# All low halves of the output projection's inputs on VectorE

## The diff under test

VectorE forms the low half of every block, in the order of the blocks; GpSimd has no work left in the drain, and TensorE waits on VectorE's semaphore alone.

```diff
@@ gpsimd, after the last unit
-            for n in range(B * BLOCKS):
-                if by_pool(n):
-                    pool.wait_ge(a_hi, n + 1)
-                    high, low = RING[n % len(RING)]
-                    nc.gpsimd.tensor_tensor(low, source(n), high.bitcast(F32), ALU.subtract).then_inc(g_lo, 1)
@@ vector
             def split_low(n):
-                if not by_pool(n):
-                    dve.wait_ge(a_hi, n + 1)
-                    high, low = RING[n % len(RING)]
-                    nc.vector.tensor_tensor(low, source(n), high.bitcast(F32), ALU.subtract).then_inc(v_lo, 1)
+                dve.wait_ge(a_hi, n + 1)
+                high, low = RING[n % len(RING)]
+                nc.vector.tensor_tensor(low, source(n), high.bitcast(F32), ALU.subtract).then_inc(v_lo, 1)
@@ tensor, output_block
-                if by_pool(n):
-                    pe.wait_ge(g_lo, n // 4 + 1)
-                else:
-                    pe.wait_ge(v_lo, n + 1 - (n + 1) // 4)
+                pe.wait_ge(v_lo, n + 1)
                 mm(dst, wh, low, start=False, stop=r == BLOCKS - 1).then_inc(s_used, 1)
```

More of the change, by code:

```diff
@@ L170, in attention_and_experts @@
         a_w, v_w = sem("a_w"), sem("v_w")
-        a_hi, v_lo, g_lo = sem("a_hi"), sem("v_lo"), sem("g_lo")
+        a_hi, v_lo = sem("a_hi"), sem("v_lo")
         s_used = sem("s_used")
@@ L232, in source @@
             return yT[:, r, c] if r < PAIRS else gT[:, r - PAIRS, c]
-        def by_pool(n):
-            return n % 4 == 3
         @block.sync
```

## The computation

```python
x = L0_attn_x                                   # (4, 512, 128)
xn = _layernorm(x)
# attention: kv = (xn @ w_kv_down) @ w_kv_up, q = xn @ w_q, causal softmax, y: (4, 512, 1024)
att_out = y @ w_out                             # w_out: (1024, 128)
# experts: h = gelu((xhat * s_e + b_e) @ w1 + bb1); out = h @ w2 + bb2; kept where top1 == e
x = x + att_out + ffn_out
```

## Baseline

| | us |
|---|---|
| median of 3 runs | 377.11 (376.52 to 377.49) |
| profiled execution, own time | 377.1 |
| its span in the trace | 375.4 |
| TensorE busy | 356.0 (95%) |
| VectorE busy | 311.8 (83%) |
| GpSimd busy | 300.0 (80%) |
| ScalarE busy | 266.0 (71%) |

### One profiled run, no edit

The page is one execution under the profiler, slowest core; times in us unless marked ns, Lnnn a source line. Parts: engine busy times, 40 slices in busy tenths (PEclk is TensorE's granted clock), DMA queues, the critical chain, the costliest instruction groups (busy, mean ns, idle before and its releaser), DMA issues.

```text
span 375.4 us, 7503 instructions
## 1 busy us (share of the span) xinstructions
PE 356.0 (95%) x2532; PEld 264.3 (70%) x2532; DVE 311.8 (83%) x1038; ACT 266.0 (71%) x790; POOL 300.0 (80%) x299
## 2 busy tenths in 40 slices
PE   3878999999999999999999999999999999988995
PEld 2657777777777777777777777777777777644673
DVE  4766888988887888999999999999998889557983
ACT  2367777766677677777777777777777888656780
POOL 2299999888888899899999999999999999612441
PEclk9999999999999999999999999999999999999999
DMA  8200000001000000210000000300000000442001
GB/s 232 85 0 3 0 2 1 2 31 56 2 10 7 2 0 3 43 64 2 1 3 0 2 3 28 114 1 3 0 2 2 0 3 0 144 117 76 30 29 56
DMA packets 15177, 10.85 MB, mean 29 GB/s; under 512 B 4194, under 2 KB 12940, under 8 KB 15116
## 3 DMA queue, kind: packets, MB, share of 16 engines
q1 hardware_dynamic: 14564, 9.92, 9.2%
q10 hardware_dynamic: 576, 0.46, 0.4%
HBM read 6.84 MB, written 1.18 MB: 21 GB/s over the span
## 4 chain that ended last, share of the span: by engine, by line
PE 86%; DVE 4%; ACT 3%; SPq 3%; DMA 2%; issue 1%; ACTq 0%; DVEq 0%
PE s L878 19%; PE by L895 19%; PE pt L886 14%; PE bx L849 8%; PE bx L855 7%; PE by L864 6%; PE by L886 4%; SPq L290 3%; PE pt L1039 2%; PE pt L1045 2%; PE pt L1040 2%; DMA yT<-in_L_attn_w_kv_up_dram 1%; ACT PR L431 1%; PE bx L800 1%; PE bx L817 1%; DVE s L644 1%
## 5 line engine op out<-in xcount | busy, mean ns | idle before, releaser
L339 POOL TENSOR_SCALAR PR<-PR,rden 128x512 f32<-128x512 f32 (+3 forms) x256 | 273.6, 1090 | 24.1 <-DVE rden L656 24.1
L431 ACT ACTIVATE PR<-s,mn 128x512 f32<-128x512 f32 (+3 forms) x256 | 131.9, 527 | 57.9 <-DVE mn L644 57.9
L644 DVE CUSTOM_DVE_ANT_0 s<-s,pos_qk 128x512 f32<-128x512 f32 (+3 forms) x256 | 117.6, 522 | 1.2 <-PE s L878 1.0
L895 PE MATMUL by<-PT,VS 128*64 128x256 f32 (+3 forms) x512 | 76.0, 439 | 0.3 <-issue 0.3
L886 PE MATMUL pt<-ident,PR 128*128 128x128 f32 x512 | 66.5, 273 | 0.3 <-DVE PT L662 0.3
L886 PEld LDWEIGHTS pt<-ident,PR 128*128 128x128 f32 x512 | 59.5, 140 | 9.7 <-issue 1.1
L895 PEld LDWEIGHTS by<-PT,VS 128*64 128x64 f32 x512 | 34.3, 136 | 39.4 <-issue 33.2
L431 ACT ACTIVATION_READ_ACCUMULATOR PR<-s,mn 128x1 f32 x256 | 52.3, 204 | 0.0
L878 PE MATMUL s<-KH,QH 64*128 64x512 f32 (+3 forms) x256 | 47.0, 364 | 2.3 <-ACT KH L416 2.3
L440 ACT ACTIVATE PT<-pt 128x512 f32<-128x512 f32 (+2 forms) x96 | 40.5, 457 | 9.7 <-PE pt L886 9.7
L662 DVE COPY PT<-pt 128x512 f32<-128x512 f32 (+2 forms) x96 | 45.6, 503 | 1.2 <-PE pt L886 1.2
(11 more groups left out here) (176 smaller groups left out, 528.7 us busy)
## 6 DMA issues: line engine op xcount, KB each, us to landing
w_qk<-w_later SPq DMA_DIRECT2D x6, 256.0 KB, 2.3
PT<-picks_dram SPq DMA_DIRECT2D x24, 64.0 KB, 2.1
yT<-in_L_attn_x_dram SPq DMA_DIRECT2D x4, 256.0 KB, 4.7
PR<-in_L_attn_x_dram SPq DMA_DIRECT2D x4, 256.0 KB, 4.2
yT<-in_L_attn_w_kv_up_dram SPq DMA_DIRECT2D x2, 384.0 KB, 5.3
w_v<-w_later SPq DMA_DIRECT2D x3, 256.0 KB, 2.5
out_dram<-VS SPq DMA_DIRECT2D x3, 256.0 KB, 2.3
w_later<-in_L_attn_w_out_dram SPq DMA_DIRECT2D x1, 512.0 KB
```

The source lines that it names most:

```text
L339: last = nc.gpsimd.tensor_scalar(rows, rows, rden[i][:, col:col + 1], None, ALU.mult)
L431: last = nc.scalar.activation(PR[i][h][:, ROWS[j]:ROWS[j] + w], src[:, c0:c0 + w], ACT.Exp, scale=-1.0, bias=mn[i][:, col:col + 1], accum_ ...
L644: last = nc.vector.tensor_tensor_reduce(out=src[:, c0:c0 + w], in0=src[:, c0:c0 + w], in1=pos_qk[:, 512 - w:512], scale=1.0, scalar=3.0e38 ...
L895: last = mm(by[h * DH:(h + 1) * DH, j * P:T], VS[s][:, j, i * P + h * DH:i * P + (h + 1) * DH], PT[h][:, j, j * P:T], start=j == 0, stop=j ...
```

## Timing with the edit

Run time stayed within half a per cent, down by 0.38%.

The change makes the kernel a little faster: 375.23 us (374.81 to 376.03, ten runs) against 376.78 us for the kernel before in its ten runs, a ratio of 0.9962 with a 95% interval of 0.9950 to 0.9974. The forecast was 375.8 us; the measured median lies just inside the lower edge of its range, 375.2 us.

A forecast was written before the change was run, and what follows sets the result against it. The drain was held by VectorE's masks waiting for DMA broadcasts until 343.57 us, then by TensorE, gapless from 348.90 us. That run starting 1.3 us earlier moves the end with it, to 375.8 us; range 375.2 to 376.8.

The forecast's parts named there:

- GpSimd slows VectorE: In the drain, a VectorE subtraction or mask takes 0.69 us alone but 1.77 us under GpSimd's 1.65 us.
- The price per half: Each GpSimd low half stalls VectorE about 1.1 us; forming it costs 0.60 us; VectorE gains about 0.5 us.
- Nothing gained earlier lasts past the mask that waits for DMA: Until 343.57 us VectorE's masks wait for DMA broadcasts whose issue queue is untouched, so earlier gains are lost there.
- Block 11 does not move, block 13 comes 1.3 us earlier: TensorE's low products: block 11 stays near 346.1 us; block 13 comes at 347.6 us against 348.90 us.
- The rest of TensorE's run only shifts: After block 13 VectorE needs 0.60 us a block, TensorE 0.69; the gapless run and its end come 1.3 us earlier.
- The rival, VectorE slow of itself and the time near 381 us: VectorE slow without GpSimd: eight further halves add about 0.60 us each between 345 and 360 us; chance of slower 0.06.

## Afterwards

### Why the prediction was right

The main cause: GpSimd formed every fourth low half, and while its subtractions read, VectorE stood still, mostly for about 1.1 us each. Two of these stalls, at blocks 11 and 15, lay just ahead of TensorE's last wait for a low half, the one for block 13. Two variants together show it. With only those two halves moved to VectorE the kernel took 375.27 us, as with all ten moved (375.23 us, against 376.78 us before). With the other eight moved and these two left it took 377.10 us.

- **GpSimd slows VectorE.** The prediction read VectorE's 1.77 us, against 0.69 us alone, as standing still under GpSimd. After the change no VectorE subtraction in the drain is stretched. With GpSimd reads put back beside the full change, whose results no engine waits for, pairs of subtractions took 2.38 instead of 1.28 us and the kernel 380.57 us; with memsets in their place 0.68 us a piece and 375.03 us. The Trainium skill, SBUF — State Buffer, section "Who interferes with whom", states that a VectorE instruction with two SBUF inputs contends with a GpSimd instruction that reads SBUF, and not with one that only writes it; these two runs agree.
- **The price per half was too general.** The prediction gave every GpSimd half a stall of 1.1 us and VectorE a gain of 0.5 us from each. In the trace before, six of the ten halves stall VectorE for 1.08 to 1.10 us and three for 0.37 to 0.69 us, and the first falls into a pause of VectorE. Together the stalls are about 8.1 us, against 6.0 us for forming ten halves at 0.60 us: a gain of about 0.2 us per half. At blocks 11 and 15, on which the forecast rests, the price was right (1.08 and 1.09 us).
- **Nothing gained earlier lasts past the mask that waits for DMA.** VectorE's mask of the last batch waits for broadcasts that SyncE issues one after another; in all six profiles it started 12.55 to 12.82 us after the first of the 24 issues. Moving the early halves (blocks 3 and 7) and the late ones without 11 and 15 gained nothing (377.10 us).
- **Block 11 does not move, block 13 comes 1.3 us earlier.** Counted from that mask, the prediction had the low products of blocks 11, 12 and 13 at about 2.5, 3.3 and 4.0 us. The trace after has them at 2.55, 3.35 and 4.04 us; block 13 was at 5.33 us before, so 1.29 us are gained.
- **The rest of TensorE's run only shifts.** From block 13's low product to the last output transposes it was 22.40 us and is 22.26 us; TensorE stayed free of waits for low halves. With the 1.29 us this makes 1.43 us, 0.38% of 376.78 us, equal to the measured ratio of 0.9962. The forecast gain of 1.3 us fell short by about 0.1 us.
- **The rival, VectorE slow of itself and the time near 381 us,** fell: VectorE's rows are 0.69 us with forty halves to form. Its own terms, eight times 0.60 us on top of 377.11 us, give 381.9 us.

The forecast's 375.8 us was counted from a median of 377.11 us in three runs; ten runs of the kernel before gave 376.78 us. That is 0.33 of the 0.57 us between forecast and measurement. What stays open is the 0.60 us by which the profile of the full change already leads when the last unit's attention values begin (327.83 against 328.43 us). That instant also varied among the other variants' profiles, from 327.23 us (with GpSimd memsets) to 328.40 us (with unused GpSimd reads). With only blocks 11 and 15 moved it was 327.64 us, though every instruction up to there is that of the kernel before. So it is probably the spread between executions; no run was made for it. The medians moved by 1.55 us and the drain by 1.43 us, so little of the measured gain lies there.

### What to carry to other kernels

Work given to a second engine is free only if that engine doesn't hold up the first: here ten of forty halves on GpSimd cost VectorE about 8.1 us of standing still, where forming those ten itself costs 6.0 us. In a trace, look for rows of one form with two durations (0.69 and 1.77 us) and lay the other engine's timeline beside them. And price such a stall only where its engine ends the last wait: moving the other eight halves gained nothing here.

### What the runs showed of the hardware

- The stall goes both ways. With the halves of blocks 11 and 15 alone moved to VectorE, a GpSimd subtraction that starts at 348.25 us, while VectorE is busy with its own, takes 2.22 us, against 1.29 us for GpSimd's two earlier ones in that run. The Trainium skill, SBUF — State Buffer, section "SBUF: two separate sides", describes this as an exclusive lock that the first to start keeps for the whole instruction. The traces agree that the other engine stands still until an instruction ends, but not on the order every time: here GpSimd also waited for VectorE's next subtraction, which started later (348.63 us) and was not stretched (0.69 us).
- In the same run VectorE's residual add at 349.62 us, with one input in PSUM and one in SBUF, took its usual 0.69 us under that same GpSimd subtraction. In the kernel before, the add at 360.00 us did the same under a GpSimd subtraction that started at 359.58 us. So whether an instruction stalls depended on its form too, and not only on its timing.
- A single late half can cost more than its own delay. In the profile with only blocks 11 and 15 left on GpSimd, TensorE waited 2.25 us, its granted clock then went to 0.50 and matmuls took 0.63 instead of 0.40 us. It does not follow every wait: in the profile with unused GpSimd reads the clock fell to 0.50 after a wait of 1.83 us, and in the kernel before it stayed at 1.00 after one of 1.76 us at the same place.
